# A recommendation-model kernel: the first pair of embedding towers one step later, tower layers in four array tiles, dense seeds in pairs

## The chip, the cores and the metric

One Trainium2 chip, one core of it. The time is the device time of one execution in microseconds (us), the median of several runs. The kernel uses TensorE (PE, its weight loads PEld), VectorE (DVE), ScalarE (ACT), GpSimd (POOL) and SyncE (SP), which issues most of the DMAs.

## What is computed

```python
# B = 1024 samples, F = 7 tables of 10000 x 64, 256 features, 512 hidden units
dense_out = relu(dense @ dw1 + db1) @ dw2 + db2                  # 32 features
idx = argmax(sparse[:, :, None] == tokenizers, axis=2)
gathered = emb_tables[table, idx]                                # (B, 7, 64)
h = relu(einsum('bfe,feh->bfh', gathered, sw1) + sb1)
sparse_out = einsum('bfh,fho->bfo', h, sw2) + sb2                # 7 x 32 features
concat = [dense_out, sparse_out]                                 # (B, 256)
outer = concat[:, :, None] * concat[:, None, :]                  # (B, 65536)
logits = relu(outer.reshape(B, -1) @ pw1 + pb1) @ pw2 + pb2
return sigmoid(logits)
```

## The kernel before, in words

Nearly all of the work is the product of the outer square with `pw1` (65536 x 512). Since `outer` is symmetric, the kernel adds the rows of `pw1` for (i, j) and (j, i) and needs half of the products. They are cut into 129 **steps** (0 to 128) of up to 256 rows each, two tiles (u = 0, 1) of 128. Steps that take their features from the same place form a round: round 0 is step 0, round 1 steps 1 to 4, round 2 step 5, round 3 steps 6 to 9 (`FIRST[3]` is 6). For each step:

- SP loads the weights, `w_ij` and `w_ji`, into a ring of four (`load_weights`), and at the first step of a round the `rows` of features from `features_dram` (`load_rows`); the rows of round 3 are issued one step late, behind the weights of step 7 (L404, L405), and wait for pair 0's features (`feat_stored[2]`, L409). What SP issues after such a wait is queued behind it.
- DVE adds `w_ij` and `w_ji` (`sum_weights`, L701), subtracts the weights' head (`weight_tails` of the step before, L707), spreads one row of features over the partitions (`spread_lower`, L726, two shuffles), subtracts the products' head (`product_tails` of the step before, L713) and multiplies (`multiply`, L738): in this order, five kinds of work for each step.
- ACT rounds weights and products to fp32r: `split_weights` (L495, it waits until PE has done the step two before) and `split_products` (L500).
- PE multiplies head x head, tail x head and head x tail: 3 terms x 2 tiles x 8 PSUM banks = 48 matmuls of 128x128 by 128x512 (`product`, L870). A bank is 4 hidden tiles x 2 halves h of the batch.

All 129 steps accumulate in the eight banks. The **towers** (the small networks of the seven tables) need two banks: steps in `TOWER_STEPS` (2, 8, 13) each run the tower of one pair of tables in banks 6 and 7 (`SPARE`). The step before it closes these banks (`closing`, `bank_closed`), ACT parks them (L579) or DVE adds them to what is parked (L771), and `tower_step` interleaves: 12 products of the other six banks, 8 transposes of the gathered rows (L967; they wait for the pair's 16 gathers, `gathered[p]`), 8 products, layer 1 (L973), 8 products, layer 2 (L979), 8 products, and then the step's 12 products of banks 6 and 7. ACT stands in between with `tower_inputs`, `tower_hidden`, `tower_features` (L558, L563, L569); in its own order it does `tower_inputs` before `split_products` of the next step. The two tables of a pair share one 128x128 block-diagonal matrix `w1` and one 128x64 `w2`, zeroed by DVE (L627, L628) and filled by DMA, so each layer is one fp32 matmul for each half of the batch. An fp32 matmul shows as two PE records.

The gathers are GpSimd's: 8 for the first table (L434) and then 48 (L460), tables in order, so the first 16 of the 48 are pair 0's. They start when DVE has the row numbers (L626).

**Step 0** needs no table: it uses the 32 dense features. PE computes the dense layer 1 in four row tiles of 13 rows (L849), ACT writes `hidden_d` (64 partitions, 1024 columns, two instructions, L483), PE makes four fp32 "seeds" (two sides x two halves, each 64 rows deep, L860 and L862) which hold every feature in the lane where it is needed, ACT adds the bias and writes them to `rows` (`lane_rows`, L504), DVE shuffles and multiplies four quarters (`early_product`, L745 and L749), ACT rounds them (`early_heads`, L513), and PE starts the products, 12 for the first term. After that the first table's tower runs inside step 0 (L921, L929, L936; L936 is two matmuls of 64 rows in the two halves of the array), its lanes go to banks 6 and 7, and the step's last 12 products follow.

ACT issues eight small and large DMAs in the beginning (dense weights, biases, tile 1 of the weights of step 0), SP the inputs, tile 0, the first table's weights, the weights of steps 1 to 3, and then ten DMAs for the pairs' `w1`, `w2`, `bias1`, `bias2` (`pairs_loaded`), on which both PE and ACT wait before their loops over the steps (L1008, L553).

Of the kernel before, what the change touches and what calls it, by code (L numbers as in the profile page):

```python
# [12 lines left out]
P = 128  # L13


def rec_kernel(nc, dense, sparse, tokens, emb, dw1, db1, dw2, db2, sw1, sb1, sw2, sb2, pw1, pb1, pw2, pb2, out):
# [37 lines left out]
    TOWER_STEPS = (2, 8, 13)  # L54
# [17 lines left out]
    with ExitStack() as ctx:  # L72
# [32 lines left out]
        hidden_d = sb("hidden_d", [E, B])  # L105
        w1_d = sb("w1_d", [P, E])
        w2_d = sb("w2_d", [E, S_OUT])
        w2_lane_d = sb("w2_lane_d", [E, 2, P])
        bias1_d = sb("bias1_d", [E, 1])
# [11 lines left out]
        w1 = sb("w1", [P, N_PAIRS, P])  # L121
        w2 = sb("w2", [P, N_PAIRS, 2 * S_OUT])
        bias1 = sb("bias1", [P, N_PAIRS])
        bias2 = sb("bias2", [2 * S_OUT, N_PAIRS])
# [40 lines left out]
        pairs_zeroed = sem("pairs_zeroed")  # L165
# [198 lines left out]
        def _(sp):  # L364
# [9 lines left out]
            with nc.allow_non_contiguous_dma(reason="a few hundred values"):  # L374
                for h in range(NH):
# [10 lines left out]
            sp.dma_start(w1[0:E, :, 0:E], sw1[1:F:2].rearrange("f e h -> e f h")).then_inc(pairs_loaded, 16)  # L386
            sp.dma_start(w1[E:P, :, E:P], sw1[2:F:2].rearrange("f e h -> e f h")).then_inc(pairs_loaded, 16)
            for s in range(1, F):
                odd = (s - 1) % 2
                sp.dma_start(w2[E * odd:E * odd + E, (s - 1) // 2, S_OUT * odd:S_OUT * odd + S_OUT], sw2[s]  # L390
                             ).then_inc(pairs_loaded, 16)
            with nc.allow_non_contiguous_dma(reason="a few hundred values"):
                sp.dma_start(bias1[:], bass.AP(sb1.tensor, E, [[1, P], [P, N_PAIRS]])).then_inc(pairs_loaded, 16)
                sp.dma_start(bias2[:], bass.AP(sb2.tensor, S_OUT, [[1, 2 * S_OUT], [2 * S_OUT, N_PAIRS]])
                             ).then_inc(pairs_loaded, 16)
                sp.dma_start(head_b1[:], pb1.rearrange("(t p) -> p t", p=P)).then_inc(head_loaded, 16)
                sp.dma_start(head_w2[:], pw2.rearrange("(t p) a -> p (t a)", p=P)).then_inc(head_loaded, 16)
# [20 lines left out]
        def _(pool):  # L418
# [7 lines left out]
                           ).then_inc(pool_consts, 1)  # L426

# [38 lines left out]
        def _(act):  # L466
            act.wait_ge(ones_ready, 1)
            nc.scalar.activation(sigmoid_warm[:], ones[0:1, :], ACT.Sigmoid)
            with nc.allow_non_contiguous_dma(reason="a few hundred values"):
                act.dma_start(bias1_d[:], db1.rearrange("(p a) -> p a", a=1)).then_inc(bias_d_loaded, 16)  # L470
                for q in (0, 1):
                    act.dma_start(w1_d[32 * q:32 * q + D_DENSE, :], dw1).then_inc(w1_d_loaded, 16)
                act.dma_start(w2_d[:], dw2).then_inc(w2_d_loaded, 16)
                act.dma_start(bias_lane[:, 1:2], bass.AP(db2.tensor, 0, [[0, P // S_OUT], [1, S_OUT], [1, 1]])
                              ).then_inc(bias_lane_loaded, 16)
                act.dma_start(bias_lane[:, 0:1], bass.AP(db2.tensor, 16, [[1, 16], [0, 8], [1, 1]])
                              ).then_inc(bias_lane_loaded, 16)
            load_weights(act, 0, tile=1)

            act.wait_ge(bias_d_loaded, 16)  # L480
            for h in range(NH):
                act.wait_ge(dense_layer1, h + 1)
                nc.scalar.activation(hidden_d[:, cols(h)].rearrange("p (b n) -> p b n", b=2),  # L483
                                     psum[0:E, 2 + 2 * h:4 + 2 * h, 0:2 * P], ACT.Relu, bias=bias1_d[:]
                                     ).then_inc(hidden_d_ready, 1)
# [16 lines left out]
            def lane_rows(n, h, side, bank):  # L502
                act.wait_ge(seed_done, n + 1)
                nc.scalar.activation(rows[:, 0, side, cols(h)], psum[:, bank, :], ACT.Identity,  # L504
                                     bias=bias_lane[:, side:side + 1]).then_inc(lane_ready, 1)
# [25 lines left out]
            act.wait_ge(lane_ready, 3)  # L531
# [3 lines left out]
            act.wait_ge(first_loaded, 7 * 16)  # L535
            act.wait_ge(first_done, 1)
# [16 lines left out]
            act.wait_ge(pairs_loaded, (2 + F - 1 + 2) * 16)  # L553
# [6 lines left out]
            def tower_hidden(p):  # L560
                for h in range(NH):
                    act.wait_ge(layer1_done, NH * p + h + 1)
                    nc.scalar.activation(hidden[:, p, cols(h)], psum[:, tower_bank(h), :], ACT.Relu,  # L563
                                         bias=bias1[:, p:p + 1]).then_inc(hidden_ready, 1)

            def tower_features(p):
                for h in range(NH):
                    act.wait_ge(layer2_done, NH * p + h + 1)
                    nc.scalar.activation(feat[:, p, cols(h)], psum[0:2 * S_OUT, tower_bank(h), :], ACT.Identity,  # L569
                                         bias=bias2[:, p:p + 1]).then_inc(feat_ready, 1)  # L570
# [35 lines left out]
        def _(dve):  # L606
            chain = [0]

            def link(ins):
# [17 lines left out]
            v.memset(w1[:], 0.0).then_inc(pairs_zeroed, 1)  # L627
            v.memset(w2[:], 0.0).then_inc(pairs_zeroed, 1)  # L628
# [9 lines left out]
            dve.wait_ge(w2_d_loaded, 16)  # L638
            v.tensor_copy(w2_lane_d[:, 1, :].rearrange("p (q r) -> p q r", r=S_OUT),
                          w2_d[:].unsqueeze(1).to_broadcast([E, P // S_OUT, S_OUT])).then_inc(w2_lane_ready, 1)  # L640
# [417 lines left out]
```

## Time and profile before

| | |
|---|---|
| median of 3 runs | 1447.36 us (1443.21 to 1447.52) |
| profiled execution | 1449.35 us, of which the span is 1447.7 us |
| PE busy | 1433.1 us, 99% of the span |
| DVE, ACT, POOL busy | 1198.0, 397.2 and 80.6 us |
| mean granted TensorE clock | 0.994 |

Times in views of the trace are microseconds from the start of the span. The span is 1.65 us shorter than the execution's own time, and that execution took 2.0 us longer than the median. A line of a timeline is: start, duration, engine, line, operation, output<-inputs, shape, count, and in brackets the idle time before it and what ended it. A busy PE is not a PE at its peak, since matmuls overlap: the distance between starts tells more than a duration.

### The profile page before, as it was taken

The numbers are of one execution on the slowest core, as the hardware profiler recorded it, in microseconds if no ns is written. First come the engines' busy times: TensorE is split into PE (matmuls) and PEld (weight loads), VectorE is DVE, ScalarE is ACT, GpSimd is POOL, SyncE is SP. The second block draws the span as 40 slices with busy tenths as digits, with TensorE's granted clock in tenths as the row PEclk, the third lists the DMA queues.
The fourth block names the chain that finished last, engine by engine and source line by source line (L and its number), as shares of the span: only waits on it lengthen the run. The fifth ranks groups of instructions, "written<-read, shape, count | busy, mean of one in ns | idle before, by whom it ended". The sixth has DMA issues, their size and how long they took to land.

```text
span 1447.7 us, 15141 instructions
## 1 busy us (share of the span) xinstructions
PE 1433.1 (99%) x6269; PEld 1174.5 (81%) x6269; DVE 1198.0 (83%) x1066; ACT 397.2 (27%) x305; POOL 80.6 (6%) x64
## 2 busy tenths in 40 slices
PE   9799999999999999999999999999999999999999
PEld 6587878888888888888888888888888888888886
DVE  7687878888888888888888888888888888888883
ACT  4323233222222222222222222222222222322323
POOL 7860000000000000000000000000000000000000
PEclk8999999999999999999999999999999999999999
DMA  7564753333342432422334332252232332234420
GB/s 208 130 165 115 174 141 116 104 117 98 103 129 87 131 102 87 132 100 87 101 108 139 99 103 87 93 168 87 94 109 87 121 111 87 90 111 118 146 86 1
DMA packets 70467, 161.89 MB, mean 112 GB/s; under 512 B 13095, under 2 KB 13095, under 8 KB 70440
## 3 DMA queue, kind: packets, MB, share of 16 engines
q1 hardware_dynamic: 67536, 158.18, 35.8%
q0 software_dynamic: 1792, 1.84, 0.6%
q10 hardware_dynamic: 1112, 1.59, 0.4%
q8 instruction: 8, 0.13, 0.0%
q14 instruction: 19, 0.16, 0.0%
HBM read 160.52 MB, written 1.05 MB: 112 GB/s over the span
## 4 chain that ended last, share of the span: by engine, by line
PE 96%; POOL 2%; DMA 1%; issue 1%; ACT 0%; DVE 0%; POOLq 0%
PE psum L870 95%; POOL tower_in L460 2%; DMA tower_in<-in_L_rec_emb_tables,row 1%; POOL first_in L434 1%; PE psum L979 0%; PE psum L973 0%; PE psum L967 0%; DMA query<-in_r_sparse_features 0%; ACT result L600 0%; PE psum L1035 0%; DVE tower_in_t L825 0%; ACT hidden L595 0%; DVE row L626 0%; DVE found L624 0%; DVE valid L622 0%
## 5 line engine op out<-in xcount | busy, mean ns | idle before, releaser
L870 PE MATMUL psum<-x_head,w_tail 128*128 128x512 f32 x2056 | 496.2, 391 | 0.0
L870 PE MATMUL psum<-x_head,w_head 128*128 128x512 f32 x2056 | 494.1, 390 | 0.0
L870 PE MATMUL psum<-x_tail,w_head 128*128 128x512 f32 x2056 | 493.3, 389 | 0.0
L870 PEld LDWEIGHTS psum<-x_tail,w_head 128*128 128x128 f32 x2056 | 385.6, 188 | 83.2 <-issue 3.2
L870 PEld LDWEIGHTS psum<-x_head,w_tail 128*128 128x128 f32 x2056 | 386.6, 188 | 81.8 <-issue 1.9
L870 PEld LDWEIGHTS psum<-x_head,w_head 128*128 128x128 f32 x2056 | 387.0, 188 | 80.6 <-ACT x_head L513 0.2
L495 ACT CAST w_head<-w_ij 128x1024 fp32r<-128x1024 f32 x128 | 134.6, 1052 | 992.4 <-PE psum L870 992.4
L707 DVE TENSOR_TENSOR w_tail<-w_ij,w_head 128x1024 fp32r<-128x1024 f32 x129 | 157.6, 1222 | 218.2 <-ACT w_head L495 218.2
L726 DVE STREAM_SHUFFLE prod<-rows 128x1024 f32<-128x1024 f32 x252 | 326.6, 1351 | 0.0
L713 DVE TENSOR_TENSOR x_tail<-prod,x_head 128x2048 fp32r<-128x2048 f32 x128 | 293.5, 2293 | 9.4 <-ACT x_head L500 9.4
L738 DVE TENSOR_TENSOR prod<-prod,rows 128x2048 f32<-128x2048 f32 x125 | 288.7, 2310 | 0.0
L500 ACT CAST x_head<-prod 128x2048 fp32r<-128x2048 f32 (+1 forms) x127 | 242.1, 1906 | 5.7 <-DVE prod L738 5.7
L701 DVE TENSOR_TENSOR w_ij<-w_ij,w_ji 128x1024 f32<-128x1024 f32 (+1 forms) x127 | 157.3, 1239 | 0.0
L460 POOL DMA_INDIRECT tower_in<-in_L_rec_emb_tables,row x48 | 71.9, 1498 | 14.6 <-issue 14.6
L967 PE MATMUL psum<-ident,tower_in 128*128 128x128 f32 x24 | 4.0, 324 | 7.8 <-DMA tower_in<-in_L_rec_emb_tables,row 7.8
L967 PEld LDWEIGHTS psum<-ident,tower_in 128*128 128x128 f32 x24 | 3.4, 169 | 8.5 <-DMA tower_in<-in_L_rec_emb_tables,row 8.3
L434 POOL DMA_INDIRECT first_in<-in_L_rec_emb_tables,row x8 | 7.7, 964 | 4.2 <-issue 2.1
L558 ACT COPY tower_in_t<-psum 128x512 f32<-128x512 f32 x6 | 3.3, 588 | 15.1 <-PE psum L967 15.1
L825 DVE SCALAR_TENSOR_TENSOR tower_in_t<-hidden,head_w,tower_in_t 128x512 f32<-128x512 f32 x6 | 4.5, 751 | 3.2 <-ACT hidden L595 3.0
L834 PEld LDWEIGHTS psum<-warm 128*128 128x128 f32 x19 | 4.2, 318 | 3.1 <-DVE warm L616 1.6
L726 DVE LOAD_MASK_SELECT prod<-rows x252 | 5.2, 21 | 1.7 <-DMA rows<-features_dram 1.7
L834 PE MATMUL psum<-warm 128*128 128x256 f32 x19 | 4.9, 425 | 1.6 <-DVE warm L616 1.6
(76 smaller groups left out, 89.1 us busy)
## 6 DMA issues: line engine op xcount, KB each, us to landing
w_ij<-in_L_rec_pw SPq DMA_DIRECT2D x256, 256.0 KB, 3.0
w_ji<-in_L_rec_pw SPq DMA_DIRECT2D x119, 512.0 KB, 4.8
rows<-features_dram SPq DMA_DIRECT2D x39, 512.0 KB
w_ji<-in_L_rec_pw SPq DMA_DIRECT2D x16, 256.0 KB, 5.0
rows<-features_dram SPq DMA_DIRECT2D x28, 128.0 KB
tower_in<-in_L_rec_emb_tables,row POOLq DMA_INDIRECT x48, 4.1
features_dram<-feat ACTq DMA_DIRECT2D x3, 256.0 KB, 2.9
w_ij<-in_L_rec_pw ACTq DMA_DIRECT2D x1, 256.0 KB, 5.8
```

What stands on the lines that cost most here:

```text
L434: pool.indirect_dma_start(out=first_in[:, 2 * j + h, :], out_offset=None, in_=emb_rows, in_offset=bass.IndirectOffsetOnAxis(ap=row[:, t, 0 ...
L460: pool.indirect_dma_start(out=tower_in[:, t, f - 1, :], out_offset=None, in_=emb_rows, in_offset=bass.IndirectOffsetOnAxis(ap=row[:, t, f: ...
L495: nc.scalar.copy(w_head[:, s % 2, 0:tiles, :], w_ij[:, s % W_RING, 0:tiles, :]).then_inc(w_head_ready, 1)
L500: nc.scalar.copy(x_head[:, s % 2, 0:tiles, :], prod[:, s % 2, 0:tiles, :]).then_inc(x_head_ready, 1)
L701: v.tensor_tensor(w_ij[:, slot, 0:tiles].rearrange(flat), w_ij[:, slot, 0:tiles].rearrange(flat), w_ji[:, slot, 0:tiles].rearrange(flat), ...
L707: v.tensor_tensor(w_tail[:, s % 2, 0:tiles, :], w_ij[:, s % W_RING, 0:tiles, :], w_head[:, s % 2, 0:tiles, :].bitcast(F32), ALU.subtract). ...
L713: v.tensor_tensor(x_tail[:, s % 2, 0:tiles, :], prod[:, s % 2, 0:tiles, :], x_head[:, s % 2, 0:tiles, :].bitcast(F32), ALU.subtract).then_ ...
L726: ins = v.stream_shuffle(prod[:, s % 2, u, :], rows[:, b, 1, :], spread_mask(s, u))
L738: ins = v.tensor_tensor(prod[:, s % 2], prod[:, s % 2], rows[:, b, 0:1, :].to_broadcast([P, 2, B]), ALU.mult)
L834: pe.matmul(psum[:, 5, 0:2 * P], warm[:, 0:P], warm[:], start=True, stop=True)
L870: return pe.matmul(psum[:, bank, :], w[:, parity, u, nt * P:(nt + 1) * P], x[:, parity, u, cols(h)], start=start, stop=stop)
L967: ins = pe.transpose(psum[:, tower_bank(h), j * P:(j + 1) * P], slots, ident[:])
```

## The change

1. `TOWER_STEPS` becomes (3, 8, 13). In pair 0's tower step the transposes stand behind 20 products (12 before), layer 1 behind 26, layer 2 behind 31 of the 36. At step 6, DVE does `product_tails(5)` before `spread_lower(6)`.
2. `w1` and `w2` are no longer block-diagonal. Each half of the batch and each table of the pair has its own quarter of the array: four matmuls of 64x64 for layer 1 and of 64x32 for layer 2, in the two row halves and two column halves. The two zeroings are gone; 12 DMAs load the operands (10 before).
3. `hidden_d` has 128 partitions (half h of the batch in partitions 64h to 64h+63) and is written by one ACT instruction; `w2_lane_d`, `w2_d` and `bias1_d` are doubled for it. The seeds run as lower h = 0, lower h = 1, upper h = 0, upper h = 1, the two halves in different row halves of the array. ACT adds the bias for the lower rows only; for the upper ones DVE's multiplication reads PSUM and adds the bias itself. The copy for `w2_lane_first` moves from DVE to ACT. PE gets three more `keep_warm` matmuls ahead of the seeds.
4. GpSimd loads the two dense columns of `bias_lane`, ahead of its gathers. SP waits for tile 1 of step 0's weights before it issues the weights of steps 1 to 3.

```diff
-    TOWER_STEPS = (2, 8, 13)
+    TOWER_STEPS = (3, 8, 13)
...
+            sp.wait_ge(early_w_loaded[1], 2 * 16)
             for s in range(1, W_RING):
                 load_weights(sp, s)
-            sp.wait_ge(pairs_zeroed, 2)
...
+            for side in range(2):
+                at = slice(E * side, E * side + E)
+                sp.dma_start(w1[at, :, :], sw1[1 + side:F:2].rearrange("f e h -> e f h")).then_inc(pairs_loaded, 16)
+                for h in range(NH):
+                    sp.dma_start(w2[at, h, :, :], sw2[1 + (side + h) % 2:F:2].rearrange("f h o -> h f o")
+                                 ).then_inc(pairs_loaded, 16)
...
+                pool.dma_start(bias_lane[:, 0:1], bass.AP(db2.tensor, 16, [[1, 16], [0, 8], [1, 1]])
+                               ).then_inc(bias_lane_loaded, 16)
+                pool.dma_start(bias_lane[:, 1:2], bass.AP(db2.tensor, 0, [[0, P // S_OUT], [1, S_OUT], [1, 1]])
+                               ).then_inc(bias_lane_loaded, 16)
...
+            act.wait_ge(bias_d_loaded, 2 * 16)
+            act.wait_ge(dense_layer1, 4)
+            nc.scalar.activation(hidden_d[:].rearrange("p (b n) -> p b n", b=2), psum[:, 2:4, 0:2 * P], ACT.Relu,
+                                 bias=bias1_d[:]).then_inc(hidden_d_ready, 1)
...
-            lane_rows(0, 0, 1, 1)
-            lane_rows(1, 0, 0, 0)
+            lower_rows(0)
             act.wait_ge(early_w_sum, 1)
             nc.scalar.copy(w_head[:, 0, 0, :], w_ij[:, 0, 0, :]).then_inc(early_w_head, 1)
-            lane_rows(2, 1, 1, 7)
-            lane_rows(3, 1, 0, 6)
+            lower_rows(1)
             early_heads(0)
...
-            v.memset(w1[:], 0.0).then_inc(pairs_zeroed, 1)
-            v.memset(w2[:], 0.0).then_inc(pairs_zeroed, 1)
...
-                ins = v.tensor_tensor(prod[:, 0, u, cols(h)], prod[:, 0, u, cols(h)], rows[:, 0, 0, cols(h)], ALU.mult)
+                ins = v.scalar_tensor_tensor(out=prod[:, 0, u, cols(h)], in0=psum[:, 6 + h, :], scalar=bias_lane[:, 0:1],
+                                             in1=prod[:, 0, u, cols(h)], op0=ALU.add, op1=ALU.mult)
...
-                spread_lower(s)
-                product_tails(s - 1)
+                if s == FIRST[3]:
+
+                    product_tails(s - 1)
+                    spread_lower(s)
+                else:
+                    spread_lower(s)
+                    product_tails(s - 1)
                 multiply(s)
...
+            for side, bank in ((1, 0), (0, 6)):
+                for h in range(NH):
+                    at = slice(E * h, E * h + E)
+                    pe.matmul(psum[:, bank + h, :], w2_lane_d[at, side, :], hidden_d[at, :], start=True, stop=True
+                              ).then_inc(seed_done, 1)
...
             def layer1(p):
                 for h in range(NH):
                     pe.wait_ge(in_t_ready, NH * p + h + 1)
-                    pe.matmul(psum[:, tower_bank(h), :], w1[:, p, :], tower_in_t[:, p, cols(h)],
-                              start=True, stop=True).then_inc(layer1_done, 1)
+                    for side in range(2):
+                        at, to = E * side, E * ((side + h) % 2)
+                        pe.matmul(psum[to:to + E, tower_bank(h), :], w1[at:at + E, p, :],
+                                  tower_in_t[at:at + E, p, cols(h)], start=True, stop=True).then_inc(layer1_done, 1)
...
+                    for side in range(2):
+                        at, to = E * ((side + h) % 2), 2 * S_OUT * h + S_OUT * side
+                        pe.matmul(psum[to:to + S_OUT, tower_bank(h), :], w2[at:at + E, h, p, :],
+                                  hidden[at:at + E, p, cols(h)], start=True, stop=True).then_inc(layer2_done, 1)
...
+                a, b, c = (20, 26, 31) if p == 0 else (12, 20, 28)
+                others(0, a)
                 transposes(p)
+                others(a, b)
                 layer1(p)
+                others(b, c)
                 layer2(p)
+                others(c, 36)
```

## Rows read from the trace of the kernel before

**Rows 1.** The page, busy time of each engine, and its chain by engine
```profile
PE 1433.1 (99%) x6269; PEld 1174.5 (81%) x6269; DVE 1198.0 (83%) x1066; ACT 397.2 (27%) x305; POOL 80.6 (6%) x64
PE 96%; POOL 2%; DMA 1%; issue 1%; ACT 0%; DVE 0%; POOLq 0%
```
**Rows 2.** The chain in order of time: start, duration, what
```profile
42.13 10.00 DMA tower_in<-in_L_rec_emb_tables,row
52.18 1.97 PE psum L967 x8
...
124.41 0.87 PE psum L967 x8
125.28 1.84 PE psum L870 x8
127.12 1.72 PE psum L973 x4
...
130.68 1.86 PE psum L979 x4
...
191.68 1250.53 PE psum L870 x5516
```
**Rows 3.** ACT's timeline, the head of the weights
```profile
41.65 1.06 ACT L495 CAST w_head<-w_ij 128x1024 fp32r<-128x1024 f32 x1 [1.24 <-PE psum L870]
...
67.32 1.05 ACT L495 CAST w_head<-w_ij 128x1024 fp32r<-128x1024 f32 x1 [4.07 <-PE psum L870]
...
121.72 1.06 ACT L495 CAST w_head<-w_ij 128x1024 fp32r<-128x1024 f32 x1 [8.02 <-PE psum L870]
...
137.34 1.05 ACT L495 CAST w_head<-w_ij 128x1024 fp32r<-128x1024 f32 x1 [4.07 <-PE psum L870]
```
**Rows 4.** Stretches: us, PE, PEld, DVE, ACT, POOL busy, clock, DMA, GB/s
```profile
41.20:52.17 10.97, 3.13 (x14) 2.25 (x12) 10.10 (x9) 1.06 (x1) 10.05 (x4) 0.88 0.68 182
52.17:56.45 4.28, 4.27 (x14) 3.76 (x15) 0.00 (x0) 2.85 (x3) 3.06 (x5) 0.50 0.49 150
```
**Rows 5.** GpSimd's timeline, gathers of the tables
```profile
28.27 1.97 POOL L460 DMA_INDIRECT tower_in<-in_L_rec_emb_tables,row  x1 [0.30 <-issue]
30.55 0.94 POOL L460 DMA_INDIRECT tower_in<-in_L_rec_emb_tables,row  x1 [0.30 <-issue]
...
33.05 7.53 POOL L460 DMA_INDIRECT tower_in<-in_L_rec_emb_tables,row  x1 [0.30 <-issue]
...
42.13 7.59 POOL L460 DMA_INDIRECT tower_in<-in_L_rec_emb_tables,row  x1 [0.30 <-issue]
```
**Rows 6.** DVE's timeline in the same stretch
```profile
29.34 1.22 DVE L707 TENSOR_TENSOR w_tail<-w_ij,w_head 128x1024 fp32r<-128x1024 f32 x1
...
32.94 2.35 DVE L713 TENSOR_TENSOR x_tail<-prod,x_head 128x2048 fp32r<-128x2048 f32 x1
...
39.62 1.39 DVE L726 STREAM_SHUFFLE prod<-rows 128x1024 f32<-128x1024 f32 x1
...
48.71 1.39 DVE L726 STREAM_SHUFFLE prod<-rows 128x1024 f32<-128x1024 f32 x1
```
**Rows 7.** DVE's timeline of step 0
```profile
9.71 0.69 DVE L776 TENSOR_TENSOR w_ij<-w_ij,w_ji 128x512 f32<-128x512 f32 x1 [2.90 <-DMA w_ji<-in_L_rec_pw]
11.14 0.01 DVE L745 LOAD_MASK_SELECT prod<-rows  x1 [0.75 <-ACT rows L504]
...
14.58 0.69 DVE L749 TENSOR_TENSOR prod<-prod,rows 128x512 f32<-128x512 f32 x1 [0.28 <-ACT rows L504]
```
**Rows 8.** PE's timeline, matmuls that share the array
```profile
5.84 0.66 PE L849 MATMUL psum<-dense_t,w_d 13*64 13x256 f32 x8 [0.19 <-DVE dense_t L631]
...
23.92 1.13 PE L936 MATMUL psum<-first_hid,w_lane_first 64*128 64x512 f32 x4
```
**Rows 9.** Timeline of SP, DVE and ACT, where features and tower weights are awaited
```profile
22.23 0.62 SPq L394 DMA_DIRECT2D bias<-in_L_rec_sb  x1
...
63.28 0.51 ACTq L572 DMA_DIRECT2D features_dram<-feat  x1
...
67.51 0.52 SPq L327 DMA_DIRECT2D rows<-features_dram  x1
...
81.11 0.01 DVE L726 LOAD_MASK_SELECT prod<-rows  x1 [0.60 <-DMA rows<-features_dram]
```

More of the change, by code:

```diff
@@ L500, in split_products, with lower_rows @@
                 nc.scalar.copy(x_head[:, s % 2, 0:tiles, :], prod[:, s % 2, 0:tiles, :]).then_inc(x_head_ready, 1)
[L502 to L505, printed above, removed]
+            def lower_rows(h):
+                act.wait_ge(seed_done, h + 1)
+                nc.scalar.activation(rows[:, 0, 1, cols(h)], psum[:, h, :], ACT.Identity, bias=bias_lane[:, 1:2]
+                                     ).then_inc(lane_ready, 1)
             def early_heads(n):
@@ L535, in _ @@
             act.wait_ge(first_loaded, 7 * 16)
+            nc.scalar.copy(w2_lane_first[:].rearrange("p (r q) -> p r q", r=S_OUT),
+                           w2_first[:].unsqueeze(2).to_broadcast([P, S_OUT, P // S_OUT])).then_inc(w2_first_ready, 1)
             act.wait_ge(first_done, 1)
@@ L846, in _ @@
             pe.wait_ge(dense_t_ready, 1)
-            for q in range(4):
-                at = slice(32 * q, 32 * q + D_DENSE)
-                ins = pe.matmul(psum[0:E, 2 + q, 0:2 * P], w1_d[at, :], dense_t[at].rearrange("p a n -> p (a n)"),
-                                start=True, stop=True)
-                if q % 2:
-                    ins.then_inc(dense_layer1, 1)
+            for h in range(NH):
+                for j in range(2):
+                    q = 2 * h + j
+                    at = slice(32 * q, 32 * q + D_DENSE)
+                    pe.matmul(psum[E * h:E * h + E, 2 + j, 0:2 * P], w1_d[at, :],
+                              dense_t[at].rearrange("p a n -> p (a n)"), start=True, stop=True).then_inc(dense_layer1, 1)
             pe.wait_ge(tok_checked, 1)
@@ L978, in layer2, with others @@
                     pe.wait_ge(hidden_ready, NH * p + h + 1)
[L979 to L980 removed]
+                    for side in range(2):
+                        at, to = E * ((side + h) % 2), 2 * S_OUT * h + S_OUT * side
+                        pe.matmul(psum[to:to + S_OUT, tower_bank(h), :], w2[at:at + E, h, p, :],
+                                  hidden[at:at + E, p, cols(h)], start=True, stop=True).then_inc(layer2_done, 1)
             def tower_step(p, step, parity):
                 low = [(term, u, bank) for term in range(3) for u in range(2) for bank in range(SPARE)]
[L984 to L987 removed]
+                def others(first, last):
+                    for n in range(first, last):
+                        if n == 0:
+                            pe.wait_ge(w_head_ready, step + 1)
+                            pe.wait_ge(x_head_ready, step + 1)
+                        elif n == 12:
+                            pe.wait_ge(w_tail_ready, step + 1)
+                        elif n == 24:
+                            pe.wait_ge(x_tail_ready, step + 1)
+                        term, u, bank = low[n]
+                        product(bank, term, parity, u)
+                a, b, c = (20, 26, 31) if p == 0 else (12, 20, 28)
+                others(0, a)
                 transposes(p)
[L989 to L991 removed]
+                others(a, b)
                 layer1(p)
[L993 to L997 removed]
+                others(b, c)
                 layer2(p)
[L999 to L1000 removed]
+                others(c, 36)
                 for h in range(NH):
```

108 lines of the change are left out of this document (39 added, 69 removed).

## Prediction

> **What bounds the kernel now.** I read the busy shares first: PE is busy for 99% of the span, and it is 96% of the chain that ended last [rows 1]. The reader sees that almost nothing but PE's own pace matters: the last 5516 products take 1250.53 us, 0.2267 us each [rows 2], and no edit touches them. An ordinary step is 48 x 0.2267 = 10.88 us. So the change can only gain where PE stands still, runs at the lower clock, or does something other than products. The chain in order of time shows where that is. It reaches back from PE to the last gather of pair 0, issued at 42.13 and landed at 52.13, and the transposes start at 52.18 [rows 2]. In the stretch from 41.20 to 52.17 PE has 3.13 us of work, an idle time of 7.8 us. In the next 4.28 us the granted clock is 0.50, which is the 1.2 GHz level, after that idle time [rows 4].
>
> ACT's heads of the weights mark the ends of PE's steps: each waits for PE to finish a step. Step 2 lasted from 41.65 to 67.32, 25.67 us; step 8, a tower step without a stall, from 121.72 to 137.34, 15.62 us [rows 3]. **The stall with its slow clock thus costs 25.67 - 15.62 = 10.05 us**, the largest thing outside the products. Smaller: one tower's transposes, layer 1 and layer 2 take 0.87, 1.72 and 1.86 us [rows 2], and step 0 starts late.
>
> Why are the gathers late? A gather takes 0.94 us and the next starts 0.30 us later, unless DVE is inside an instruction with two operands in SBUF [rows 5, 6]. The gather at 28.27 met such an instruction and went on at its end, 29.30. The gathers at 33.05 and 42.13 started 0.1 us behind the start of L713 and took 7.53 and 7.59 us: they ended 1.0 us after the shuffles at 39.62 and 48.71 had begun, so they sat out four DVE instructions back to back. Each window of shuffles lets two gathers through, and a third misses it by 0.1 us.
>
> **The tower in step 3.** PE has an ordinary step 2 to do while the gathers finish, and meets the transposes 20 products into step 3. Step 1 ends at 41.65, less the gain in step 0 (0.9, below), 40.75; plus 10.88 plus 20 x 0.2267 = 4.53 makes 56.2. If the last gather gets through in the second window it ends at 48.71 - 0.9 + 2.2 = 50.0, and 2.4 us of flight (49.72 to 52.13) lands it at 52.4: 3.8 us to spare. Parking the banks waits only for the end of step 2 and lies beside products. **Gain 10.05 us.** Layer 1 then follows 6 products (1.36 us) behind the transposes, layer 2 after 5 (1.13): ACT has `split_products` (1.9 us) and two `hidden` instructions (1.4 us) in that time, so I expect PE to wait 0.3 us for the second half, and count that below.
>
> **The tower layers.** Layer 1 and 2 now cost 1.72 + 1.86 us. Four fp32 matmuls in four array tiles have no row of their own. Nearest are L936, two matmuls of 512 columns in two row halves, 1.13 us, and L849, four in four row tiles, 0.66 us for 256 columns [rows 8]; in sequence they would take 1.72 and 4 x 0.43 = 1.7. So tiles overlap nearly fully, and I take 1.15 us for a layer: gain (1.72 - 1.15) + (1.86 - 1.15) = 1.28 per tower, 3.8 for three, less the 0.3 above and something for the two changes of the array's partition at each layer: **gain 3.0 us**. Bounds: if column halves do not overlap, each layer is two L936 in sequence, 2.26 us, a loss of (0.54 + 0.40) x 3 = 2.8; full overlap without overhead (0.86 a layer) is a gain of 5.6. A rule speaks against the edit: the Trainium skill (TensorE: Matmul & The Clock Gate, Part 3, Packing small matmuls) says that a weight load overlaps running matmuls only when its row group differs, and here the third matmul uses the rows of the first. By that rule the layer comes in pairs: that is rival B. Against it stands L936, whose two passes on the same rows leave no gap [rows 8].
>
> **Step 0.** The first products need the first sum of weights, at 9.71, behind a DMA. Then DVE waited 0.75 us for ACT's lane rows and 0.28 us again at 14.58 [rows 7]. Seeds in pairs (1.13 us for a pair at full clock, double at half) end the lower ones by 9.9 at the latest, and ACT no longer writes the upper ones, so both waits go; the copy on DVE (0.35 us) goes too, to an ACT that idles there. DVE's four multiplications from PSUM may cost 0.05 us more each. The second tile of weights arrives earlier since SP's 3 MB no longer compete. Sum 0.75 + 0.28 + 0.2 - 0.2, rounded down for what PE's clock does there: **gain 0.9 us**, bounds -1.0 (the clock stays low longer, as PE now waits between groups of three products) and 1.4. The warm matmuls lie in PE's idle time ahead of the seeds and cost nothing; that the two doubled dense loads end 0.6 us later is covered by `hidden_d`, not written before 7.5.
>
> **The queues.** POOL's two bias DMAs precede the gathers. No row shows a plain DMA of POOL; by the nearest, a gather of 0.94 + 0.30, they end at 4.5 and start the first gather (4.01 before) 0.5 us late; the lower bound is nothing. First-table transposes have cover, pair 0 is rival A. SP's wait moves the weights of steps 1 to 3 from 9.6 to some 11.5, and behind them queue 12 DMAs instead of 10: the last, at 22.23 before [rows 9], goes out near 25.5 and lands by 28.5; PE asks at 29.5. Cost 0, bound 2. Rows of round 3: pair 0's features leave at 63.28 now, are reloaded at 67.51 and awaited until 81.11 [rows 9]. After the change I get 63.7 by following ACT (transposes 57.1, layer 1 59.6, `hidden` until 61.1, layer 2 62.2, two `feat` of 0.7), so the rows are there at 63.7 + 17.8 = 81.5; shuffles 2.6, multiplication 2.3 and rounding 1.9 give 88.3. PE wants step 6 after 56.2, the rest of step 3 (28 products 6.35, transposes 0.87, layers 2.3, wait 0.3) and two steps of 10.88, at 87.8. **Cost 0.4 us** (the end of a matmul trails its start by 0.1), bounds 0 and 3. Before, PE came more than 10 us later, so this cover is now used up. Tails before the shuffle at step 6 cost nothing and keep step 5 from the same wait.
>
> **Sum**: 10.05 + 3.0 + 0.9 - 0.4 = 13.55 us off the profiled execution's 1449.35: **1435.8**. That execution is 2.0 above the median, so against the runs it may come out 2 lower.
>
> **Rivals.** *A, the stall moves.* DVE comes 0.9 us earlier and POOL 0.5 later, so 11 gathers of the 16 may be out before L713 starts (31.9), where 13 were before. Then the windows take 12 and 13, 14 and 15, and the sixteenth is stuck until the third window: 48.71 + 9.09 - 0.9 + 1.0 = 57.9, landed 60.3, PE waits 4.1 us and perhaps runs at half clock for as long as before (2.7 us lost). 1435.8 + 4.1 + 1.4 = 1441.3. For it: I count 11 or 12, and 0.1 us decides. Against it: 1.97 us at 28.27 shows gathers that get in at the first boundary; then it lands at 55.8, no wait. The Trainium skill (SBUF — State Buffer, Who interferes with whom) reports that `tensor_tensor` did not stall such a DMA; by that, rival A could not occur. The two rows of 7.5 us disagree, so I give it weight. *B, column halves in sequence*: a loss of 2.8 in place of a gain of 3.0, 1441.6. *C, late loads*: tower weights or the rows of round 3 later by 2.5 us: 1438.3. *D, slower*: tiles that neither overlap nor follow each other without a gap. A record of 0.64 us (L936: 1.13 for two pairs) eight times is 5.1 us a layer; six layers lose 6 x 3.3 = 20 us, against 10.6 from the rest: 1458. It decides from 3.6 us a layer. Against it both rows of group 8. *E*: the gathers, not PE's place, set the end and slip by whole windows, so that nothing is gained: 1447. But once ACT and DVE stand still behind the tower, nothing holds POOL, as it went at 1.25 us a gather then; I see no way past 62.
>
> **The numbers.** Forecast 0.49, A 0.25, B 0.12, C 0.07, D 0.03, E 0.04. The range takes in A and B with their clock loss and, below, the median's 2 us and the tiles' best case: 1431.5 to 1443. 0.3% is 4.3 us, about what a measurement of this kernel can tell from no change. Under 1443.0 lie the forecast, A, B and C, less their tails: faster 0.89, same 0.07, slower 0.04.
>
> **What would show it.** Right: no DMA in the chain after 45, step 2 of 10.9 us between two heads, step 3 of some 14.6, L973 and L979 with four matmuls in 1.1 to 1.2 us, first product near 12.5. Wrong: PE idle ahead of the transposes near 56 (A), layers of over 2 us (B), PE waiting at 29.5 or 87 (C). The prediction fails as a whole if the tower step still lasts over 20 us.

## The result and the profile after

The changed kernel takes 1442.33 us, the median of 16 runs (1440.6 to 1443.7). The kernel before, run beside it, takes 1447.44 us (16 runs, 1442.01 to 1451.31). The ratio is 0.9963, with an interval of 0.9951 to 0.9975: the change saves 5.1 us, 0.37%, where 11.6 against the median shown was forecast. The time lies in the stated range, near its upper end, and the direction is right; the size is less than half of what was forecast. That it lies in the range is luck: the range went up to 1443 to take in rivals A and B, and neither happened.

The profiled execution after took 1441.79 us with a span of 1440.1 and a mean granted clock of 0.997. Against the 1449.35 of the one before that is 7.56 us, where the sum said 13.55.

The page gives the busy time by engine, and below it the shares of the chain that ended last:

```profile
PE 1425.3 (99%) x6296; PEld 1168.7 (81%) x6296; DVE 1200.2 (83%) x1063; ACT 395.6 (27%) x303; POOL 76.1 (5%) x66
...
PE 95%; DVE 2%; DMA 2%; issue 1%; ACT 0%; ACTq 0%; SPq 0%; DVEq 0%
```

PE is the bound as in [rows 1], but the chain now holds DVE and DMA. Where they stand is in the chain in order of time (start, us, what):

```profile
4.55 5.22 DMA w_d<-in_L_rec_dw
...
10.31 3.81 PE psum L873 x8
...
26.96 31.99 PE psum L881 x140
58.95 0.87 PE psum L979 x8
59.82 1.37 PE psum L881 x6
61.20 1.02 PE psum L987 x8
62.21 1.35 PE psum L881 x5
63.56 1.03 PE psum L995 x6
66.04 2.95 DMA features_dram<-feat
69.57 15.21 DMA rows<-features_dram
84.90 2.63 DVE prod L733 x2
...
117.24 1.32 DVE w_ij L708
119.31 1.16 PE psum L979 x8
120.47 1.84 PE psum L881 x8
122.31 1.02 PE psum L987 x8
123.33 2.04 PE psum L881 x8
125.38 0.99 PE psum L995 x8
...
177.38 0.87 PE psum L979 x8
```

Three things are to be seen. The gather that ended the old stall [rows 2] is gone: from 26.96 PE multiplies for 32 us and goes into the transposes without a wait. The layers L987 and L995 take 1.0 us each, where they took 1.72 and 1.86. And two waits are new: a load of `w_d` of 5.22 us before the seeds, and the rows of round 3, 15.21 us, from which the chain runs through DVE until the transposes of step 8.

ACT's heads mark the ends of PE's steps, as in [rows 3]:

```profile
32.73 1.06 ACT L503 CAST w_head<-w_ij 128x1024 fp32r<-128x1024 f32 x1 [1.43 <-PE psum L881]
43.56 1.06 ACT L503 CAST w_head<-w_ij 128x1024 fp32r<-128x1024 f32 x1 [2.23 <-PE psum L881]
54.44 1.06 ACT L503 CAST w_head<-w_ij 128x1024 fp32r<-128x1024 f32 x1 [2.10 <-PE psum L881]
68.77 1.05 ACT L503 CAST w_head<-w_ij 128x1024 fp32r<-128x1024 f32 x1 [2.76 <-PE psum L881]
```

The mark of the end of step 1, 41.65 before, is now 43.56: 1.91 us late. Step 2 then takes 10.88 us instead of 25.67, and step 3 takes 14.33 instead of 10.88: together 11.34 less. PE's two new idle times are in its timeline (start, busy, what, idle time before it and what ended it):

```profile
91.98 3.88 PE L881 MATMUL psum<-x_head,w_head 128*128 128x512 f32 x16 [1.48 <-ACT x_head L508]
...
119.31 1.16 PE L979 MATMUL psum<-ident,tower_in 128*128 128x128 f32 x8 [2.60 <-DVE parked L780]
```

**The account**, by the start of the last 5516 products (191.68 before [rows 2], 184.14 after, so 7.54 us earlier): start-up +1.9; steps 2 and 3 -11.3; the two waits +4.4 (1.48 and 2.60 as shown, and 0.3 more, from e2 below, where they are gone and the transposes of step 8 start 4.42 us earlier); towers 2 and 3 -2.4, as from the start of the transposes to the end of layer 2 they took 8.13 us each before and take 7.06 and 6.76 now. The sum is -7.4, and 0.1 is rounding. All of it is against the one profiled execution of the kernel before; a second one (b_again) differs from it in step 0 and in step 2.

DVE's timeline has the cause of both losses. Its first row answers to the start of [rows 7], its last to [rows 9]:

```profile
9.80 0.23 DVE L646 COPY w_lane_d<-w_d 128x128 f32<-128x128 f32 x1 [3.66 <-DMA w_d<-in_L_rec_dw]
...
11.37 0.69 DVE L785 TENSOR_TENSOR w_ij<-w_ij,w_ji 128x512 f32<-128x512 f32 x1 [1.15 <-issue]
...
84.88 0.01 DVE L733 LOAD_MASK_SELECT prod<-rows  x1 [10.91 <-DMA rows<-features_dram]
...
87.55 2.34 DVE L745 TENSOR_TENSOR prod<-prod,rows 128x2048 f32<-128x2048 f32 x1
89.82 1.21 DVE L708 TENSOR_TENSOR w_ij<-w_ij,w_ji 128x1024 f32<-128x1024 f32 x1
90.95 1.22 DVE L714 TENSOR_TENSOR w_tail<-w_ij,w_head 128x1024 fp32r<-128x1024 f32 x1
```

The dense seeds' weights come at 9.8, and DVE, which works in order, does the first sum of weights behind them, after 1.15 us more in which it waits for no other engine, at 11.37 instead of 9.71. The rows of round 3 come at 84.88 instead of 81.11, and from there DVE has no gap: it is busy for 33.97 of the 34.00 us from 85 to 119. The SP queue shows what runs beside those rows:

```profile
69.01 0.52 SPq L328 DMA_DIRECT2D rows<-features_dram  x1
69.57 0.54 SPq L330 DMA_DIRECT2D rows<-features_dram  x1
70.16 1.19 SPq L306 DMA_DIRECT2D w_ij<-in_L_rec_pw  x2
...
72.04 1.25 SPq L306 DMA_DIRECT2D w_ij<-in_L_rec_pw  x2
```

The weights of steps 8 and 9, 2 MB, are issued within 4 us behind the rows. From the second issue to the use of the rows it is 15.3 us here; in the kernel before it was 13.0 (68.07 to 81.11), with the weights of one step behind it. From 74 to 84 us all DMA engines are busy, at 194 GB/s.

### The profile page after: what moved, and what is told of

It is laid out like the page before. It is cut to its first block, busy times and chain, and to the rows that moved or that the text cites. A ratio compares the mean times of both kernels' runs of the same rounds, so it can differ in the third digit from the quotient of the medians.

```text
span 1440.1 us, 15193 instructions
## 1 busy us (share of the span) xinstructions
PE 1425.3 (99%) x6296; PEld 1168.7 (81%) x6296; DVE 1200.2 (83%) x1063; ACT 395.6 (27%) x303; POOL 76.1 (5%) x66
## 4 chain that ended last, share of the span: by engine, by line
PE 95%; DVE 2%; DMA 2%; issue 1%; ACT 0%; ACTq 0%; SPq 0%; DVEq 0%
PE psum L881 94%; DMA rows<-features_dram 1%; DVE prod L733 1%; DMA w_d<-in_L_rec_dw 0%; DVE w_ij L708 0%; DVE prod L745 0%; PE psum L873 0%; DVE w_tail L714 0%; PE psum L987 0%; PE psum L995 0%; DMA features_dram<-feat 0%; PE psum L979 0%; DVE prod L757 0%; DVE x_tail L720 0%; DVE prod L752 0%
## 5 line engine op out<-in xcount | busy, mean ns | idle before, releaser
L733 DVE STREAM_SHUFFLE prod<-rows 128x1024 f32<-128x1024 f32 x252 | 329.9, 1368 | 0.0
L471 POOL DMA_INDIRECT tower_in<-in_L_rec_emb_tables,row x48 | 65.5, 1364 | 14.6 <-issue 14.6
L873 PE MATMUL psum<-hidden_d,w_lane_d 64*128 64x512 f32 x8 | 3.8, 1094 | 3.4 <-DVE bad_count L652 3.4
```

Source lines behind the costliest of these rows:

```text
L471: pool.indirect_dma_start(out=tower_in[:, t, f - 1, :], out_offset=None, in_=emb_rows, in_offset=bass.IndirectOffsetOnAxis(ap=row[:, t, f: ...
L733: ins = v.stream_shuffle(prod[:, s % 2, u, :], rows[:, b, 1, :], spread_mask(s, u))
```

## The experiments

Two theories stood: **W**, the seeds' weights are late because small loads went out behind and beside large ones; **R**, the rows of round 3 are late because the weights of steps 8 and 9 share the DMA engines with them. Each edit is against the changed kernel unless said otherwise. The kernel before, run beside the experiments in three batches, the first two on one chip and the third on another, had medians of 1447.1 (beside e1 to e4), 1445.38 (e5, e6, e8, e9) and 1446.44 (b_again, e10, e12, e13). Its runs fall into groups (see b_again), and the median moves with the share of each group, so kernels are compared below by their own times, and by the ratio only with the kernel before.

**e1: one load for both halves, weights ahead of the biases.**

```
-  for h in range(NH): act.dma_start(bias1_d[E*h:E*h+E, :], ...)
-  for h in range(NH): act.dma_start(w2_d[E*h:E*h+E, :], dw2)
+  act.dma_start(w2_d[:], AP(dw2.tensor, 0, [[0, NH], [S_OUT, E], [1, S_OUT]]))
+  act.dma_start(bias1_d[:], AP(db1.tensor, 0, [[0, NH], [1, E], [1, 1]]))
```

> The changed kernel (1442.33 us) with the dense layer 2 weights and the dense bias each loaded by one DMA for both halves of the partitions, the weights first: they are issued near 2.7 and 3.3 us, ahead of SP's large tile 0 of the weights (3.6). Theory W, the doubled load lands late (5.2 us, at 9.8) because it is queued behind that tile on the same DMA engines: it lands by 5.5, the seeds start near 7.7 instead of 10.3, step 0 ends 2 to 2.6 us earlier (32.5 to about 30.2). Rival, the seeds wait for something else in that stretch or the first weight sum (tile 0) holds the rest anyway: below 0.7 us. Since VectorE then comes earlier, the rows of round 3 are awaited just as long (they hang on step 3), and the total should fall by the same 2 us, to about 1440.

1441.1 us, ratio 0.9954 [0.9939, 0.9968]. The load was issued at 2.66, and the copies moved from 9.80 to 8.05; step 0 ended 0.73 us earlier. But at 8.05 DVE was not waiting for this load. It had been held by another small one, the tokens' (issued at 3.19, 39 KB), and went straight on from there to the copies:

```profile
7.53 0.29 DVE L641 TENSOR_TENSOR tok_bad<-tok,tok_want 80x125 f32<-80x125 int32 x1 [2.36 <-DMA tok<-in_L_rec_tokenizers]
```

The changed kernel has the same instruction at 5.54. So when the seeds' weights landed here isn't known, only that it was by 8.05. W holds as to the place, but another small load took the place of the late one.

**e5: the weights of step 0's tile 0 wait for the seeds' weights.**

```
+  sp.wait_ge(w2_d_loaded, 2 * 16)
   load_weights(sp, 0, tile=0)
```

> The changed kernel with SP issuing tile 0 of step 0's weights only after both dense layer 2 loads have landed. In e1_dense_one the load was issued at 2.7 and still took 5.4 us to land, so being ahead in issue is not enough. Theory W2: small loads take 5 us and more once the 256 KB weight loads are in flight on the same DMA engines. Then here the second load (issued 4.55) lands in 2 to 2.5 us, by 7.0, and the copies start at 7.0 instead of 9.8; tile 0 is issued near 7.0 and lands near 12 to 13, so that the first weight sum moves from 11.4 to about 12.5 and the total hardly changes. Rival: the doubled loads (64 partitions each, two DMAs) or ACT's queue are slow by themselves: they land at 9 or later here too.

1442.22 us, ratio 0.9980 [0.9961, 0.9999]. The copies moved from 9.80 to 7.12, 2.5 us after the second load's issue: the large tile had held the small load up. But the first sum moved to 12.34, after 4.74 us of waiting for `w_ji`, and step 0 ended only 0.15 us earlier. One wait was exchanged for the other.

**e2: the rows of round 3 alone.** SP waits for them before it issues the weights of steps 8 and 9.

```
   load_rows(sp, r)
+  if r == 3:
+      sp.wait_ge(rows_loaded[buffer_of(r)], row_count(r))
```

> The changed kernel with SP waiting, after it has issued the rows of round 3, until they have landed, before it issues the weights of steps 8 and 9. Theory R, the rows take 15.2 us to land because 1 to 2 MB of weights share the DMA engines with them: they land within 9 us (by 79), step 6 on TensorE starts without its 1.5 us wait, the parked banks are added in time (2.8 us at step 8), total 4 us less, about 1438. Rival, the rows are slow by themselves (1 MB read four and eight times over from the same places, beside gathers): they land after 13 us or more, and the gain is under 1.5 us; or the weights of step 8 come late in their place and cost it back.

1437.27 us (1437.09 to 1437.58), ratio 0.9935 [0.9912, 0.9959]: 5.1 us less than the changed kernel, for one wait. DVE's timeline:

```profile
80.13 0.01 DVE L735 LOAD_MASK_SELECT prod<-rows  x1 [6.09 <-DMA rows<-features_dram]
```

And PE's:

```profile
90.40 3.79 PE L883 MATMUL psum<-x_head,w_head 128*128 128x512 f32 x16
...
114.89 1.04 PE L981 MATMUL psum<-ident,tower_in 128*128 128x128 f32 x8
```

Alone, the rows take 10.5 us from their second issue. They come at 80.13, step 6 and the transposes of step 8 have no idle time in brackets, and the transposes start 4.4 us earlier than in the changed kernel. R holds.

**e3: e1 and e2 together.**

> Both edits of e1_dense_one and e2_rows_alone together. If theories W and R both hold and do not share a bound: 2 + 4 us less than the changed kernel, about 1436. If step 0's gain makes TensorE come earlier to a point that still waits for the rows, only about 4 of the 6.

1436.9 us (1436.27 to 1437.55), ratio 0.9927 [0.9902, 0.9952]. Of the 1.2 us that e1 gave alone, 0.4 come on top of e2.

**e6: without SP's wait for `early_w_loaded`.**

```
-  sp.wait_ge(early_w_loaded[1], 2 * 16)
```

> The changed kernel without SP's wait for tile 1 ahead of the weights of steps 1 to 3. Theory Q: the wait costs and gives nothing that reaches the end (tower weights land long before TensorE asks): step 0 ends within 0.5 us of the changed kernel's and the time stays at 1442 within 1 us. Rival: without it 3 MB compete with tile 1 (12.6 in the changed kernel), the second sum comes later and step 0 ends 1 us or more later.

1442.3 us, ratio 0.9990 [0.9976, 1.0004]. The ends of the steps are where they were: this wait neither costs nor gives.

**e8: e2 with the layers as before** (block-diagonal weights, two matmuls a layer).

```
-  for side in range(2):
-      at, to = E * side, E * ((side + h) % 2)
-      pe.matmul(psum[to:to + E, tower_bank(h), :], w1[at:at + E, p, :], tower_in_t[at:at + E, p, cols(h)], ...)
+  pe.matmul(psum[:, tower_bank(h), :], w1[:, p, :], tower_in_t[:, p, cols(h)], ...)
```

> e2_rows_alone (1437.27 us) with the tower layers whole again: block-diagonal weights, one matmul for each half, their ten loads and two zeroings. Theory T: the tiles gave what the trace shows, 1.37 us a tower (8.13 to 6.76 us between transposes and the last products), all of it on TensorE's path now that nothing waits for rows: 4.1 us more, 1441.4. Rival: part of it lies beside waits for ScalarE, 2 us more or less, 1439.

1441.21 us (1441.08 to 1442.12), ratio 0.9973 [0.9957, 0.9989]. Beside e2's 1437.27, on the same chip, that makes the tiles worth 3.9 us (with the two zeroings, and ten loads in place of 12). The chain of e8 has the old prices:

```profile
61.31 1.72 PE psum L986 x4
63.02 1.15 PE psum L882 x5
64.18 1.86 PE psum L992 x4
```

**e4: the first tower back in step 2** (and the old order on DVE at step 6), with the tiles and the seeds kept.

```
-  TOWER_STEPS = (3, 8, 13)
+  TOWER_STEPS = (2, 8, 13)
```

> The changed kernel with the first pair's tower back in step 2 (12, 20 and 28 products between, VectorE's old order at step 6), all else as changed. In the changed kernel's trace the sixteenth gather ended at 42.5 and should land by 44.9, before step 2's transposes (46.3). Theory G, the stall of the kernel before is gone by that alone (VectorE's multiplications from PSUM and a later VectorE let 15 gathers out instead of 13), and the move to step 3 only used up the cover of the rows: no stall, no wait for the rows, 4 us less than the changed kernel, about 1438. Rival, the move is what removed the stall: TensorE idles ahead of step 2's transposes again and the time is 1447 or more.

The median of 10 runs is 1441.31 us, ratio 0.9967 [0.9945, 0.9989], but it lies between two groups of runs: three took 1436.98 to 1437.99, seven 1440.25 to 1443.81. The profile caught the fast kind (1437.99): the tower step 2 takes 14.28 us between two heads, without a wait for a gather (all 16 of the pair were through before the first long hold, at 35.90), and the rows of round 3 keep DVE waiting for 0.92 us, at 72.83. So in some executions the gathers are in time in step 2, and then this beats the changed kernel by over 4 us. No profile shows the slower seven.

**b_again: the kernel before, profiled a second time.**

> The kernel before, unchanged, profiled again. Its executions fall in groups near 1441.5, 1447 and 1450 us. Theory G2: the groups are the number of gathers of pair 0 that are out before VectorE runs without a gap, and the group near 1441.5 has no wait ahead of step 2's transposes and a granted clock of 1.00. So this profile shows, by its own time: near 1441.5, step 2 in 15.6 to 17 us and the sixteenth gather landed before 45; near 1447, a wait of some 5 us or more; near 1450, the 7.8 us already seen. Rival: step 2 lasts the same 25 us in every group and the groups come from elsewhere.

It took 1448.38 us (span 1446.7), and PE waited 5.2 us where the first profile has 7.8. The chain:

```profile
42.04 8.59 DMA tower_in<-in_L_rec_emb_tables,row
50.67 1.97 PE psum L967 x8
```

GpSimd's timeline in the same stretch:

```profile
34.22 7.51 POOL L460 DMA_INDIRECT tower_in<-in_L_rec_emb_tables,row  x1 [0.31 <-issue]
42.04 0.95 POOL L460 DMA_INDIRECT tower_in<-in_L_rec_emb_tables,row  x1 [0.30 <-issue]
43.29 7.64 POOL L460 DMA_INDIRECT tower_in<-in_L_rec_emb_tables,row  x1 [0.30 <-issue]
```

The last gather of the pair is the one at 42.04. GpSimd was done with it at 42.99, yet it landed near 50.6, just after DVE's four instructions without a shuffle among them (43.37 to 50.04) had ended. The pooled runs of the kernel before fall into three groups: 1440.6 to 1442.5 (granted clock 1.00), 1445.4 to 1448.5 (mostly 0.997 to 0.999) and 1449.4 to 1452 (0.993 to 0.996), with few between. The two profiles, 1449.35 and 1448.38, are of the third, at its lower end, and of the second. The first was not caught.

The two profiles part in step 0, before any of these gathers. The dense layer 1 took 0.66 us in [rows 8], and here:

```profile
5.83 1.13 PE L849 MATMUL psum<-dense_t,w_d 13*64 13x256 f32 x8
```

Step 0 ends at 31.99 instead of 30.81, and 14 gathers of pair 0 are through before the first hold of 7.5 us, where 13 were. The granted clock reads 1.00 from 8 to 28 us here, and 0.50 from 10 to 16 us in the first profile. Of the two kernels below that keep the old dense part, e9 shows the course of b_again (1.13, 31.99) and e12 that of the first profile (0.66, 30.86). Why an execution takes the one or the other is open.

**e9: the kernel before with the tower in step 3 and the wait of e2** (with the tower's 20, 26 and 31 products and DVE's order at step 6, which belong to the move), nothing else of the change.

```
-  TOWER_STEPS = (2, 8, 13)
+  TOWER_STEPS = (3, 8, 13)
...
+  if r == 3:
+      sp.wait_ge(rows_loaded[buffer_of(r)], row_count(r))
```

> The kernel before with the tower of the first pair in step 3 alone (20, 26, 31 products, VectorE's order at step 6), and SP's wait for the rows of round 3 as in e2_rows_alone. Seeds, layers, dense loads and bias loads as before. Theory S: the move takes away the stall and its spread, so all executions lie within 1.5 us of each other; step 0 ends 1.9 us earlier than in the changed kernel, the layers cost 4.1 us more: 1437.3 + 4.1 - 1.9 = 1439.5 us. Rival: the sixteenth gather slips behind VectorE again (rival A of the prediction), and some executions cost 4 to 7 us more: a spread of over 4 us and a median of 1442 or more.

1440.42 us, ten runs from 1440.4 to 1440.79, ratio 0.9969 [0.9956, 0.9982]. The spread of 11 us is gone. Steps 2 and 3 together take 26.48 us (42.83 to 69.31), 10.07 less than in the first profile of the kernel before (36.55) and 7.94 less than in b_again (34.42). GpSimd's timeline shows another course of the same gathers:

```profile
34.22 3.05 POOL L462 DMA_INDIRECT tower_in<-in_L_rec_emb_tables,row  x1 [0.30 <-issue]
37.57 1.90 POOL L462 DMA_INDIRECT tower_in<-in_L_rec_emb_tables,row  x1 [0.30 <-issue]
39.78 1.96 POOL L462 DMA_INDIRECT tower_in<-in_L_rec_emb_tables,row  x1 [0.30 <-issue]
42.04 0.95 POOL L462 DMA_INDIRECT tower_in<-in_L_rec_emb_tables,row  x1 [0.30 <-issue]
```

The gather at 34.22 starts when it does in b_again, to 0.01 us, and gets through in 3.05 us instead of 7.51. DVE's instruction beside it starts at 34.17 in b_again and at 34.18 here. Which of the two happens is not set by these times, and stays open.

**e13: the old order on DVE at step 6** (shuffle, then tails).

```
-  if s == FIRST[3]: product_tails(s - 1); spread_lower(s)
-  else: spread_lower(s); product_tails(s - 1)
+  spread_lower(s); product_tails(s - 1)
```

> The changed kernel with VectorE's old order at step 6 (spread first, then the product tails of step 5). In the changed kernel the rows of round 3 are there at 84.9 and TensorE asks for the tails of step 5 at 86.7. Theory: the tails come behind the wait, two shuffles (2.6) and the subtraction (2.3), at 89.8, TensorE waits 3 us in step 5; the tails and the multiplication then follow each other, so most of it stays: 2 to 3.5 us more than 1442.33. Rival: the wait for the tails replaces the waits of steps 6 and 8 and the time stays within 1 us.

1443.74 us, ratio 0.9988 [0.9975, 1.0001]: 1.4 us more than the changed kernel, less than expected. The profiles agree: from the end of step 0 to the end of step 8 it is 99.85 us (34.00 to 133.85), and 98.44 in the changed kernel (32.73 to 131.17). PE now waits inside step 5, for tails that stand behind the late rows:

```profile
90.50 3.91 PE L876 MATMUL psum<-x_tail,w_head 128*128 128x512 f32 x11 [2.37 <-DVE x_tail L720]
```

**e12: e2 with the dense part as before** (seeds one at a time, upper rows through ACT, one load of each dense tensor, bias loads on ACT, no wait on SP).

> e9_step3_only (1440.42 us) with the array tiles of the tower layers added, so e2_rows_alone with seeds, dense loads, lane biases and SP's order as before the change. Theory D: parts add up; the tiles are worth the 3.94 us that they were between e8_whole_layers and e2_rows_alone, so 1436.5 us, and the dense part of the change costs 0.8 us (1437.27 against this). Rival: the dense part pays once it is not masked, and this is 1438 or more.

1436.4 us (1435.32 to 1436.83), ratio 0.9945 [0.9928, 0.9962], beside 1437.27 for e2 on another chip: the dense part of the change costs about 0.9 us by the medians. Step 0 ends at 30.86 instead of 32.79, 1.9 us earlier, but the profiled execution is one of only two near 1435.4; the other four took 1436.4 to 1436.8. So the cost is 0.8 to 1.9 us, by the course that step 0 takes (see b_again).

**e10: e2 with the seeds' weights issued early**, one half on SP ahead of the tokens, the other on ACT ahead of the biases.

```
+  sp.dma_start(w2_d[0:E, :], dw2).then_inc(w2_d_loaded, 16)
   sp.dma_start(tok[:], ...)
...
+  act.dma_start(w2_d[E:P, :], dw2).then_inc(w2_d_loaded, 16)
   for h in range(NH): act.dma_start(bias1_d[E*h:E*h+E, :], ...)
```

> e2_rows_alone (1437.27 us) with the two dense layer 2 loads issued ahead of the weight tiles: one by ACT ahead of the biases (2.7 us), one by SP ahead of the tokens (3.1 us). Tile 0 moves 0.6 us later. Theory W2 (small loads are slow once the weight tiles are in flight): both land by 6.5, the seeds start by 8.0 instead of 10.4, step 0 ends 1 us earlier (32.6 to 31.6), 1436.3 us. Rival, as e1_dense_one hinted with tokens late in their place: another small load (tokens, bias) is late instead, and the gain is under 0.5 us.

1435.7 us (1434.86 to 1436.04), ratio 0.9943 [0.9924, 0.9962], the fastest kernel of the study. DVE's timeline:

```profile
7.81 0.21 DVE L648 COPY w_lane_d<-w_d 128x128 f32<-128x128 f32 x1
...
10.21 0.69 DVE L787 TENSOR_TENSOR w_ij<-w_ij,w_ji 128x512 f32<-128x512 f32 x1 [1.89 <-DMA w_ji<-in_L_rec_pw]
```

The copies stand 2 us earlier (as in e1 DVE was held by the tokens until 7.28, and not by these loads), and what is awaited next is again the large tile. Step 0 ends at 30.91. Beside e12 on the same chip the median is 0.7 us lower, but the profiled executions end alike (spans of 1433.7 and 1433.6): with the loads in this order the dense part no longer costs, and whether it gains is not settled.

## Why the prediction was right in direction and wrong in size

Two terms of the sum failed: the gain in step 0 (0.9 us forecast, 1.9 lost) and the cost of the rows of round 3 (0.4 forecast, 4.4 measured).

**The tower in step 3: right.** Steps 2 and 3, the first tower's layers included, give 11.3 us in the profile (14.33 us for step 3, 14.6 forecast), no gather is in the chain, and ACT kept up. e9 shows this part by itself: 10.07 us against the profile from which 10.05 was forecast. Against b_again it is 7.9.

**The tower layers: right, a little low.** 1.15 us a layer was taken, 1.02 and 1.0 were measured; e8 gives 3.9 us where the sum had 3.0. Rivals B and D are refuted by the chain. All eight weight loads of a layer, those of the matmuls that share rows too, are done while the first matmuls run (L987 has matmuls from 61.12 to 62.21):

```profile
61.12 0.21 PEld L987 LDWEIGHTS psum<-tower_in_t,w 64*64 64x64 f32 x8 [0.35 <-issue]
```

The Trainium skill (TensorE: Matmul & The Clock Gate, Part 3, Packing small matmuls) has a weight load overlap only when its row group differs. The trace does not agree with that rule here.

**Step 0: wrong, in sign too.** The step that failed is "that the two doubled dense loads end 0.6 us later is covered". It added only the issue time of two more DMAs. In the kernel before, the one load was issued at 3.56 and took 1.9 us; now the last of the two was issued at 4.55, after SP had issued the first tile of step 0's weights (3.58), and took 5.22. It landed 4.3 us later, not 0.6; e5 shows that without the large tile beside it the copies can run at 7.12. The copies then held the first sum on DVE. 1.9 us were lost instead of 0.9 gained, profile against profile. Against b_again, whose step 0 ended at 31.99, it is 0.7, and by time e12 makes it 0.9. e10, which differs from e2 only in the order of the loads, gets back 1.9 us of step 0 and 1.6 us of the time (on another chip): that order was the cause.

**The rows of round 3: the mechanism named, the term far too small.** 0.4 us was taken, with a bound of 3; it was 4.4. "17.8 us from the features' issue to the rows" came from [rows 9], with the weights of one step behind the rows; now there are two. From the second issue to the use it is 10.5 us alone (e2), 13.0 before, 15.3 after. As the second issue itself followed the features' sooner (3.5 us instead of 4.8), only 1.0 us is left of that: 18.84 us in place of the 17.8. It made the first wait of PE 1.48 us. The larger part of the miss is the second step that failed: I counted only that first wait. DVE has no spare time in steps 6 to 8 to catch up, so its lateness is paid again, as 2.60 us at step 8, where parking waits on it. How much of that second wait would be left with the rows at 81.5, as forecast, no run shows. This is rival C, at 4.4 in place of the 2.5 us it was given. e13 confirms that the reordering at step 6 helps, by 1.4 us.

**SP's wait and GpSimd's DMAs: right.** The wait let the weights of step 1 go out at 12.61 (11.5 forecast), and e6 measures nothing for it. The two plain DMAs of GpSimd took 0.74 and 0.73 us, and the first gather started at 3.87 (4.01 before), not later.

**Rival A did not happen**, although its price, like B's, comes near the time measured. (The prediction names 2.7 us of lost clock for A and adds 1.4.) Fifteen gathers of pair 0 were through before the hold, and the sixteenth ended at 42.47:

```profile
33.71 0.94 POOL L471 DMA_INDIRECT tower_in<-in_L_rec_emb_tables,row  x1 [0.30 <-issue]
34.95 7.52 POOL L471 DMA_INDIRECT tower_in<-in_L_rec_emb_tables,row  x1 [0.30 <-issue]
```

DVE ran later than A assumed, because step 0 was late, so this run does not test the count of A. e10 does, as its step 0 ended at 30.91: 13 gathers were out before DVE's run, where A counted 11 or 12, and the fourteenth was held for 3.06 us only. The Trainium skill (SBUF — State Buffer, Who interferes with whom) reports that in a probe `tensor_tensor` did not stall such a DMA, and in the same list that a DVE instruction with two inputs in SBUF contends with a GpSimd instruction that reads SBUF. 7.52 us here and 7.51 in b_again stand against the first and would fit the second; 3.05 in e9 shows that the hold is not a matter of course.

**The base of the sum: a spread read as noise.** Profile against profile, 6.0 us are missing (13.55 - 7.56): 2.8 in step 0, 4.0 at the rows, less some 0.7 that steps 2, 3 and the layers gave more. Against the medians the forecast was 11.6 and 5.1 came, 6.5 less: the same 6.0, and 0.5 by which the profiled execution after lies below its own median. The base is not a part of that miss, but it is why the change gives 7.56 us in the profiles and only 5.1 in the medians: the first profile lies 1.9 us above the median of the kernel before. The idle time of 7.8 us was seen there, 5.2 in b_again, and the fastest runs before, 1440.6 to 1442.5, are as fast as the changed kernel. The prediction noted the 2.0 us and read them as noise that might make the result 2 us lower; at least in part it was the stall's own spread. What sets the group was not settled. That the first group has no gather wait is what its time and e4's fast runs suggest; no profile shows it.

## What to carry to other kernels

Before a consumer is moved towards a transfer's landing, list what is issued behind that transfer: here one wait that held 2 MB of weights back until the rows had landed saved 5.1 us, as much as the whole change. Small loads that a chain needs belong ahead of the first large ones, and a longer list of them is not paid by its issue time alone; moving one up can make another the late one (e1). When the runs of a kernel spread by more than they should, find out to which of them the profile belongs before its stall is entered in a sum.

## What was not expected of the hardware

- A gather held by DVE got through in 3.05 us in e9 and in 7.51 in b_again, from the same start at 34.22.
- A gather whose instruction had ended on GpSimd at 42.99 landed at 50.6, behind DVE's run of instructions.
- An 8 KB load took 1.9 us when it was issued at 3.56 (before) and 5.2 when at 4.55 (after), beside the 256 KB tiles. The tokens' load of 39 KB, issued at 3.19, 0.4 us before the first tile, took 4.3 us in e1.
- The rows of one round took 10.5 us from their second issue with nothing issued behind them (e2) and 15.3 with 2 MB of weights behind (13.0 before, with 1 MB): later transfers on the queue slow earlier ones down.
